# Adding an output bias to reloaded residual rows instead of storing a biased copy of them

### What does this kernel compute?

```python
x = x + _L0_xattn_ref(_layernorm(x, axis=-1), ctx_1024, itok_BxS_0_511, L0_xattn_Wq, L0_xattn_Wkv, L0_xattn_Wo)
x = x + _L0_ffn_ref(_layernorm(x, axis=-1), L0_ffn_rhs)
x = x + _L1_xattn_ref(_layernorm(x, axis=-1), ctx_1024, ctx_1024, L1_xattn_in_proj_weight, L1_xattn_in_proj_bias, L1_xattn_out_w, L1_xattn_out_b)
x = x + _L1_ffn_ref(_layernorm(x, axis=-1), L1_ffn_w_switch, L1_ffn_b_switch, L1_ffn_w1, L1_ffn_b1, L1_ffn_w2, L1_ffn_b2)
...
# in _L1_xattn_ref:
out = ctx @ out_w.T + out_b
```

### What does the change do?

The biased copy is no longer made or stored. Layer 1 loads its residual rows from `x2_scratch`, and GpSimd adds the bias to them in place (`bias_xb`), before VectorE's `residual` uses them. In a stage of the loop, the four additions stand behind the second half of `tail_root` and ahead of `add_residual` and `x_root`. The last two supertiles have theirs in the drain behind the loop. The bias moves from a buffer of its own into `zrow`, once the stores of `zrow` have landed, so its load moves from the start to stage 7 or later. ScalarE's `tail_norm` waits for the residual addition that reads `xn` instead of the store of the copy.

```diff
-    x2b_dram = nc.dram_tensor("x2b_scratch", [T, D], fp32, kind="Internal").ap()
...
-        bo_sb = sb("bo_sb", [P, D], fp32)
...
+        bo_sb = zrow[:, 0:D]
...
-            load(bo_sb[:, :], bo1.to_broadcast([P, D]), ld_w["bo"])
...
             def bias_rows(s, j):
                 sp.wait_ge(res_done, NSUB * (s - 1) + j + 1)
-                if layer(s) == 0:
-                    load_x(s, j, xb, xb_load)
-                else:
-                    sp.wait_ge(x2b_store[j], 16 * (s - NSUP + 1))
-                    load(xb[:, j, :], x2b_tiles[NSUB * (s - NSUP) + j, :, :], xb_load[j])
+                load_x(s, j, xb, xb_load)
...
                 if i == 7:
                     sp.wait_ge(wq_done, 2)
                     load(w_stage, chunked(wo1), ld_w["wo1"])
+                    sp.wait_ge(slot_zero, 16 * E * RT)
+                    load(bo_sb, bo1.to_broadcast([P, D]), ld_w["bo"])
...
-                    for j in range(NSUB if layer(TT) == 0 else 0):
-                        n = NSUB * TT + j
-                        sp.wait_ge(x2b_done, n + 1)
-                        load(x2b_tiles[n, :, :], xn[:, j, :], x2b_store[j])
...
-            def add_bias(s, j):
-                pool.wait_ge(x2_done, NSUB * s + j + 1)
-                if s == 0 and j == 0:
+            def bias_xb(s, j):
+                pool.wait_ge(xb_load[j], 16 * (s + 1))
+                if s == NSUP and j == 0:
                     pool.wait_ge(ld_w["bo"], 16)
-                g_.tensor_tensor(xn[:, j, :], xs0[:, j, 0:D], bo_sb[:, :], ALU.add).then_inc(x2b_done, 1)
+                g_.tensor_tensor(xb[:, j, :], xb[:, j, :], bo_sb, ALU.add).then_inc(xb_biased, 1)
...
                 if real(TT):
                     tail_root(TT, 1)
+                if real(O) and layer(O) == 1:
+                    for j in range(NSUB):
+                        bias_xb(O, j)
                 if int8_tail:
                     for j in range(NSUB):
                         add_residual(TT, j)
-                    for j in range(NSUB):
-                        add_bias(TT, j)
                 if real(X) and X > 0:
                     x_root(X)
...
             tail_root(LAST - 2, 1)
+            for j in range(NSUB):
+                bias_xb(LAST - 1, j)
             tail_root(LAST - 1, 0)
+            bias_xb(LAST, 0)
+            bias_xb(LAST, 1)
+            bias_xb(LAST, 2)
             tail_root(LAST - 1, 1)
+            bias_xb(LAST, 3)
             scatter_rows(LAST - 2)
...
             def tail_norm(s, j):
                 act.wait_ge(t_shift_done, 2 * s + j // 2 + 1)
                 if s <= NSUP:
-                    wait(act, x2b_store[j], 16 * s)
+                    wait(act, x2_done, NSUB * (s - 1) + j + 1)
...
             def residual(s, j):
                 dve.wait_ge(o_done, NSUB * s + j + 1)
-                dve.wait_ge(xb_load[j], 16 * (s + 1))
                 if layer(s) == 0:
+                    dve.wait_ge(xb_load[j], 16 * (s + 1))
                     wait(dve, x2_store[j], 16 * s)
-                    wait(dve, x2b_done, NSUB * (s - 1) + j + 1)
...
                 else:
+                    dve.wait_ge(xb_biased, NSUB * (s - NSUP) + j + 1)
                     if s < LAST:
                         wait(dve, slot_store[s % 2], 16 * NSUB * ((s - NSUP) // 2))
                     if s in (NSUP, NSUP + 1):
                         dve.wait_ge(x2_store[j], 16 * NSUP)
-                        dve.wait_ge(x2b_done, NT)
```

More of the change, by code:

```diff
@@ L49, in build @@
     inv_dram = nc.dram_tensor("inv_scratch", [2, HPC, KC * SUP], fp32, kind="Internal").ap()
-    x2b_dram = nc.dram_tensor("x2b_scratch", [T, D], fp32, kind="Internal").ap()
     x_tiles = x.rearrange("(n p) d -> n p d", p=P)
-    x2b_tiles = x2b_dram.rearrange("(n p) d -> n p d", p=P)
     x2_tiles = x2_dram.rearrange("(n p) d -> n p d", p=P)
@@ L258, in build @@
         c_mul, c_hi_done, c_lo_done = sem("c_mul"), sem("c_hi_done"), sem("c_lo_done")
-        o_done, res_done = sem("o_done"), sem("res_done")
+        o_done, res_done, xb_biased = sem("o_done"), sem("res_done"), sem("xb_biased")
         t_stats, t_aggr, t_var, t_rstd_done, t_shift_done, tn_done = (
@@ L264, in build @@
         x2_store = [sem(f"x2_store{j}") for j in range(NSUB)]
-        x2b_done, x2b_store = sem("x2b_done"), [sem(f"x2b_store{j}") for j in range(NSUB)]
         rt_done, rt_evac, r_log, r_log_evac, r_lt, r_lt_evac = (
```

### What did one profiled run look like?

One profiled execution on the slowest core, in us unless ns is written; L12 is line 12 of the kernel. 1 busy time (PEld: TensorE's weight loads), 2 busy tenths in 40 slices (PEclk: granted clock), 3 DMA queues, 4 the chain that ended last, 5 costly groups with the idle time before them and its releaser, 6 DMA issues.

```text
span 1239.9 us, 23491 instructions
## 1 busy us (share of the span) xinstructions
PE 1150.1 (93%) x8848; PEld 853.3 (69%) x8864; DVE 878.1 (71%) x1548; ACT 676.5 (55%) x1037; POOL 292.8 (24%) x315
## 2 busy tenths in 40 slices
PE   6889899999999999899999999884999999999996
PEld 5655556556566556566667666463999999999995
DVE  5546977788788877988888878575565665665662
ACT  3353375675665666746655654542565565565561
POOL 6330325616533323221121011022010120120120
PEclk9798899999999999999999999995999999999998
DMA  9103033553541524333352342475645845945810
GB/s 323 45 35 112 19 121 120 180 155 112 163 146 69 170 74 133 106 121 111 95 165 82 87 115 79 129 251 177 220 157 211 307 148 205 326 153 181 313 39 18
DMA packets 89245, 178.98 MB, mean 144 GB/s; under 512 B 9651, under 2 KB 10291, under 8 KB 87232
## 3 DMA queue, kind: packets, MB, share of 16 engines
q1 hardware_dynamic: 85312, 169.54, 41.6%
q0 software_dynamic: 3840, 8.18, 1.8%
HBM read 139.63 MB, written 42.53 MB: 147 GB/s over the span
## 4 chain that ended last, share of the span: by engine, by line
PE 58%; DVE 25%; issue 6%; ACT 4%; DMA 4%; POOL 1%; SPq 1%; DVEq 0%; POOLq 0%; ACTq 0%
PE bank L304 14%; PE bank L305 14%; PE bank L306 14%; DVE negm L1111 9%; PE bank L1683 3%; DVE inv L1171 2%; DVE cT_lo L1190 2%; PE bank L1761 2%; DMA c_full<-inv_scratch 2%; DVE xs L1207 1%; PE bank L1709 1%; PE bank L1579 1%; PE bank L1591 1%; DVE amax L1231 1%; PE bank L1713 1%
## 5 line engine op out<-in xcount | busy, mean ns | idle before, releaser
L701 ACT ACTIVATE probs<-bank 128x512 f32<-128x512 f32 x256 | 131.8, 603 | 79.0 <-PE bank L1690 79.0
L1111 DVE TENSOR_REDUCE negm<-bank 128x4 f32<-128x512 f32 x256 | 158.5, 682 | 12.3 <-PE bank L1646 9.8
L304 PE MATMUL bank<-tT_hi,w_hi 128*128 128x256 f32 x512 | 145.9, 285 | 2.0 <-DVE tT_lo L1503 2.0
L306 PE MATMUL bank<-tT_hi,w_lo 128*128 128x256 f32 x512 | 145.8, 285 | 0.0
L305 PE MATMUL bank<-tT_lo,w_hi 128*128 128x256 f32 x512 | 145.8, 285 | 0.0
L1497 DVE TENSOR_TENSOR w_lo<-w_raw,w_hi 128x2048 fp32r<-128x2048 f32 x32 | 73.3, 2289 | 71.6 <-ACT w_hi L958 71.6
L672 POOL DMA_INDIRECT out<-y_sb,tok_id x16 | 41.4, 2590 | 341.0 <-DVE y_sb L1529 338.5
L304 PE MATMUL bank<-xT_hi,wq_hi 128*128 128x512 f32 x256 | 108.0, 422 | 3.2 <-DVE qT_lo L1158 1.4
L958 ACT ACTIVATE w_hi<-w_raw 128x2048 fp32r<-128x2048 f32 x32 | 61.2, 1912 | 84.3 <-PE bank L306 84.3
L304 PE MATMUL bank<-wo_hi,cT_hi 128*128 128x512 f32 x240 | 101.4, 423 | 1.6 <-DVE xs L1207 1.6
L304 PEld LDWEIGHTS bank<-tT_hi,w_hi 128*128 128x128 f32 x512 | 99.2, 194 | 3.5 <-issue 2.4
(11 more groups left out here) (250 smaller groups left out, 2580.7 us busy)
## 6 DMA issues: line engine op xcount, KB each, us to landing
w_raw<-in_w SPq DMA_DIRECT2D x64, 1024.0 KB, 11.1
c_full<-inv_scratch SPq DMA_DIRECT2D x60, 256.0 KB, 4.5
xa<-in_x SPq DMA_DIRECT2D x32, 256.0 KB, 5.8
xb<-in_x SPq DMA_DIRECT2D x32, 256.0 KB, 2.7
x_scratch<-xs SPq DMA_DIRECT2D x32, 256.0 KB, 5.2
x2b_scratch<-xn SPq DMA_DIRECT2D x32, 256.0 KB, 2.0
xa<-x_scratch SPq DMA_DIRECT2D x32, 256.0 KB, 5.0
xb<-x2b_scratch SPq DMA_DIRECT2D x32, 256.0 KB, 2.9
```

The lines of the kernel that those rows point to most:

```text
L304: nc.tensor.matmul(out, a_hi, b_hi, start=start, stop=False)
L306: return nc.tensor.matmul(out, a_lo, b_hi, start=False, stop=stop)
L701: a.activation(probs[:, g, :], st_bank[g][:, :], ACT.Exp).then_inc(exp_done, 1)
L1111: v.tensor_reduce(negm[:, :, g, m], r_bank(m, g)[:, :].rearrange("p (j k) -> p j k", j=NSUB), AX.X, ALU.max, negate=True).then_inc(max_don ...
```

### How fast was the old version?

| | |
|---|---|
| time, median of 3 executions | 1241.67 us (1241.06 to 1243.89) |
| the profiled execution's own time | 1241.67 us |
| span of the trace | 1239.9 us |
| busy over the span: PE, DVE, ACT, POOL | 93%, 71%, 55%, 24% |
| stage 330 to 380 us (layer 0), 50 us: PE, DVE, POOL busy | 48.40, 40.74, 23.94 us |
| stage 669 to 714 us (layer 1), 45 us: PE, DVE, POOL busy | 44.18, 37.82, 7.38 us |
| the chain that ended last: PE, DVE, DMA, POOL | 58%, 25%, 4%, 1% |
| bias additions of GpSimd, 32 of them | 43.8 us, mean 1397 ns |
| stores of the biased copy, 32 of 256 KB | 2.0 us from issue to landing, median |
| loads of the biased copy, 32 of 256 KB | 2.9 us from issue to landing, median |

### Did it help?

Change in run time: +0.52%.

| | before | changed |
|---|---|---|
| time, median of 13 executions | 1242.87 us (1239.29 to 1246.35) | 1249.57 us (1246.32 to 1253.75) |
| ratio, 95% interval | | 1.0052 (1.0038 to 1.0066) |
| the profiled execution's own time | 1241.67 us | 1251.68 us |
| span of the trace | 1239.9 us | 1249.9 us |
| DVE busy | 878.1 us | 899.2 us |

The change is slower by 0.52%, some 6.5 us by that ratio. It does write 8.39 MB less. The two profiled executions differ by 10.0 us, more than the medians (6.7 us), so the traces are compared stage by stage, and the medians decide on the size.

The account below looks back on a forecast made before the run. TensorE was taken to bound the kernel where the change acts; overlap of +0.6 to +2.4 us, against some tenths gained in the first layer, gave +0.8 us: 1242.4 us, range 1239.6 to 1245.2 us.

Parts of the forecast that it names:

- no change as the likeliest case: Whole kernel: within 0.2% of the time before, chance 0.61; faster by more 0.15, slower by more 0.24.
- the size of the overlap: Second layer: GpSimd additions beside VectorE's multiplications cost 0.1 to 0.3 us for each of eight stages, +0.6 to +2.4 us.
- TensorE bounds layer 1, and GpSimd has room: Second layer: TensorE busy 44.18 of 45 us in one stage; GpSimd instructions count only through what waits for them.
- The first layer gains 0 us: First layer: VectorE's 0.57 us wait for the inverse root goes, then it idles for ScalarE; gain 0, at most 4 us.
- The stores and loads of the biased copy wait for nothing on the path: Removed 32 stores of 256 KB and the loads: nothing on the path waits for them; no size given.
- The additions have to be done only by mid-stage: Second layer: 32 in-place additions needed before the residual additions, mid-stage, leaving over 10 us.
- The inverse root of x moves 3 to 5 us later: Second layer, GpSimd: the x root moves some 3 to 5 us later, its user comes about 10 us after it.

### Why was the prediction wrong?

The prediction said 1242.4 us with a range up to 1245.2 us and no change as the likeliest case; it took 1249.57 us beside 1242.87 us, slower by 0.52% (0.38% to 0.66%). The step that failed is the size of the overlap: it counted 0.1 to 0.3 us for each stage of layer 1, from GpSimd's additions beside large multiplications of VectorE alone, and left out the small instructions of VectorE that ScalarE waits for. Stages 10 to 14, at full granted clock, grew by about 1 us each. (A stage runs here from VectorE's first reciprocal on the sums to that of the next; 3 to 6 are in layer 0, 9 is where the layers meet, 10 to 15 are in layer 1.)

**The main cause.** GpSimd's bias additions stand directly behind the GpSimd instruction that releases VectorE's layer-norm tail, and beside them some of VectorE's instructions with operands in SBUF do not run: here a copy, and instructions with two inputs in SBUF. Two instructions on 128x2 elements took 1.26 and 1.24 us instead of 0.17 and 0.15 us, each ending with the addition beside it. ScalarE started the normalisation 2.19 us later, and with it the copy `c_raw` behind it, which empties a bank of PSUM. The last of TensorE's transposes of those rows wait for that copy: from the first of them to the next product it took 1.75 us instead of 0.85 us, and stages 10 to 12 of layer 1 grew by 0.9 to 1.1 us each. The six stages 10 to 15 grew by 6.56 us together, 5.13 us of it in stages 10 to 14. The last 1.43 us, in stage 15, are TensorE's clock: granted 0.95 there instead of 1.00, with TensorE busy for 26.95 us instead of 25.45 us; that the additions bring this drop about is not shown. Shown for the whole loss: with the additions cut to one column (the bias of the other columns is left out) and everything else of the change left in, the kernel took 1243.2 us, beside 1241.81 us of the kernel before run alongside (ratio 1.0005, 0.9988 to 1.0022). With the additions whole, but the first three held back until VectorE's small instructions were done and the fourth until VectorE's four 128x512 multiplications that write `c_full` were, it took 1243.86 us (ratio 1.0011, 0.9992 to 1.0029), and stages 10 to 15 took 251.96 us instead of 252.07 us.

The Trainium skill's page "SBUF — State Buffer", section "Who interferes with whom", says that GpSimd shares a pair of SBUF ports with VectorE, that a VectorE copy in a two-port mode contends for it, as does a VectorE instruction with two SBUF inputs against a GpSimd one that reads SBUF, and that whichever issues first holds it for the whole instruction. The traces agree: the copy (one SBUF input) and `t_shift` (two) ended within 0.1 us of a GpSimd addition's end; that the copy was in a two-port mode is not shown. Two kinds of instructions were not held up: row statistics, with one input in SBUF, and reductions out of PSUM. In the kernel before, GpSimd added from 378.97 to 384.44 us in layer 0, and beside it VectorE's statistics of rows in SBUF and its reductions out of PSUM read

```profile
379.48 2.46 DVE L1028 BATCH_NORM_STATS2 moments<-xa 128x6 f32<-128x512 f32 x4
...
382.76 2.48 DVE L1111 TENSOR_REDUCE negm<-bank 128x4 f32<-128x512 f32 x4
```

and where GpSimd was idle, in layer 1, the statistics took 2.46 us (at 601.98 us) and the reductions 2.48 us (at 610.36 us).

**Point by point.**

- TensorE bounds layer 1, and GpSimd has room: true and no protection. GpSimd was not late with anything that anybody waited for; it was in the way.
- The first layer gains 0 us: held. The four stages 3 to 6 took 48.43, 48.45, 48.45 and 50.85 us, as before. VectorE's 0.57 us of waiting became idle time in front of its next wait, 4.88 us instead of 4.09 us.
- The stores and loads of the biased copy wait for nothing on the path: held; with one-column additions the kernel was no faster than before.
- The additions have to be done only by mid-stage, so over 10 us are left: right as a deadline, and it misled. An addition has no cost by its deadline here, but by what VectorE does while it runs. The first three, whose rows had landed, followed GpSimd's inverse root without a wait and began 0.06 us ahead of VectorE's copy, which had to wait for that root.
- The overlap costs 0.1 to 0.3 us for each of eight stages: this is the term of the sum that failed. (Eight times 0.1 us is also 0.8 us, not the 0.6 us that it gave as the least.) The prediction looked for the overlap only at the large multiplications. There it was near: 1.10 us lost (3.60 us instead of 2.50 us) where about 0.8 us was forecast, with 0.71 us of idle time behind them. The small instructions were not looked at; they lost 2.2 us in a stage, which reached TensorE through ScalarE. A whole stage lost about 1.0 us.
- The inverse root of x moves 3 to 5 us later, and its user comes later still: held. In the stage looked at (the 11th) it ended 16.30 us behind the stage's start instead of 11.21 us, and its user `shift` began at 21.68 us without a wait.

**The two overlaps do not add up.** With the first three additions held back alone the kernel took 1247.46 us (ratio 1.0045, 1.0022 to 1.0068), with the fourth alone 1247.87 us (1.0041, 1.0026 to 1.0057); together they gave nearly all back. The delay of the small instructions reaches TensorE through ScalarE, that of the multiplications through VectorE's row maxima behind them. TensorE's waits in stages 10 to 14 show it. In the changed kernel and in the one with only the fourth addition held back it waited 2.3 us for ScalarE's `c_raw`, in five waits; the kernel before, the one with the first three held back and the one with both edits have no such wait. With the first three held back alone its score products waited 2.3 us for the maxima, in four waits, against 0.3 us in the kernel before and 0.2 us with both edits. Each is enough to lengthen a stage, and while one is there, the other lies in its shadow.

**What stays open.** How much the first overlap costs alone: the kernel that kept only the second one spread over 10.5 us, and its traced execution lost only 2.1 us in stages 10 to 15 where its median lost 5.6 us. Its ten executions had granted clocks of 0.963 to 0.973 over the span, so the clock may have a share in that spread; it is not sized. Nor is it shown why the clock fell in stage 15 of the changed kernel and not in the kernel before. Spare additions put into the kernel before, with its transfers untouched, gave a ratio of only 1.0018 (1.0000 to 1.0037); in their trace two of the three small instructions got through between two additions, and TensorE waited for VectorE's maxima (3.2 us in stages 10 to 14) and never for `c_raw`, so the first overlap was hardly rebuilt there. Nor do the runs exclude a remainder of up to 0.29% in the kernel with both edits.

### What carries over to other kernels?

Work moved onto an idle GpSimd is priced by what VectorE runs beside it, not by GpSimd's spare time. Look above all at what the same semaphore releases on VectorE: a short copy or a short instruction with two inputs in SBUF can cost a whole GpSimd instruction if it comes second, and here such instructions headed a chain. Put long GpSimd instructions where VectorE reads PSUM or takes row statistics, ask which engine TensorE waits for in each variant, and when two delays are found in one stage, remove both before judging either.

### What did the runs show of the hardware?

- A VectorE instruction of 0.15 to 0.17 us lasted 1.23 to 1.26 us beside a GpSimd addition of 128x512 float32; four multiplications from SBUF lost 1.10 us beside one addition, which itself took 1.64 us instead of 1.26 us. Both sides pay.
- Between two GpSimd additions issued without a wait one small VectorE instruction got through; where GpSimd waited for each addition to end, two did.
- VectorE's row statistics of 128x512 float32 in SBUF took 2.46 us for four in the midst of GpSimd's additions and 2.46 us without them; four reductions out of PSUM took 2.48 us either way.
- TensorE's granted clock was 0.59 and 0.56 over two stretches of 2 us in stage 15 of the changed kernel, which cost 1.50 us of busy time, and 1.00 in the same stage of the kernel before.
- The same kernel, unchanged, took 47.75 us in one execution and 51.21 us in another for the stage where the layers meet, as a broadcast through DRAM landed 2.0 us later and TensorE's granted clock there was 0.97 instead of 1.00 (busy 44.99 us instead of 43.31 us), while its spans were 1239.9 and 1239.8 us. Single traces of this kernel are read by stages that repeat, not by their spans.
